# Padding the rows of bf16 weight copies in DRAM, and reordering GpSimd's queue around the output projection

## The diff under test

Each row of `w_bf` in DRAM is made 64 elements (128 bytes) longer; the copies write, and the loads read, the first 4096 elements of each row. In GpSimd's queue the bias of tile 3 goes ahead of the last four copies, and three of these move into the block of the second shared chunk, one after each of the next waits. The first load of a shared chunk thereby comes after one of the four copies and no longer after all.

```diff
-        dram("w_bf", [len(W_BF), P, CHUNK], BF16, kind="Internal")
+        dram("w_bf", [len(W_BF), P, CHUNK + 64], BF16, kind="Internal")
...
-            e.dma_start(out=d["w_bf"][i], in_=src).then_inc(self.pre_sem[i % 3], 16)
+            e.dma_start(out=d["w_bf"][i, :, 0:CHUNK], in_=src).then_inc(self.pre_sem[i % 3], 16)
...
+        biased(3)
+        to_bf16(44)
         e.wait_ge(self.ao_out, 32)
-        for i in range(44, 48):
-            to_bf16(i)
         for f in range(8):
             if f == 1:
-                biased(3)
+                to_bf16(45)
                 biased(4)
+                to_bf16(46)
                 biased(5)
+                to_bf16(47)
                 e.wait_ge(self.tile_out[3], 16)
                 e.wait_ge(self.stt_done, 4)
...
-            e.dma_start(out=self.ring[:, slot * CHUNK:(slot + 1) * CHUNK], in_=d["w_bf"][i]).then_inc(self.ring_bf[slot], 16)
+            e.dma_start(out=self.ring[:, slot * CHUNK:(slot + 1) * CHUNK], in_=d["w_bf"][i, :, 0:CHUNK]).then_inc(self.ring_bf[slot], 16)
```

## The computation

```python
x = x + attn(layernorm(x))        # latent q and kv, rotary halves, 16 heads, out @ Wo.T + bo
x = x + ffn(layernorm(x))
# ffn: h = rmsnorm(x); top 2 of 8 experts per token, weights normalised
#   moe = sum over the 2 experts of w * ((silu(h @ w_gate) * (h @ w_up)) @ w_down)
#   sh  = (silu(h @ sw_gate) * (h @ sw_up)) @ sw_down
#   return moe + sh
```

## Where the time went without the edit

| What | Value |
|---|---|
| median of three runs | 1586.64 us |
| the profiled execution: its own time | 1594.52 us |
| the profiled execution: span, slowest of 8 cores | 1593.0 us |
| spans of the cores | 1573.2 to 1593.0 us |
| busy TensorE / VectorE / ScalarE / GpSimd | 1371.1 / 484.6 / 601.6 / 329.4 us |
| chain that ended last: TensorE / DMA | 57% / 20% |
| chain: stores of x tiles to `base_d` | 4% |
| chain: loads of `w_bf` into the ring | 2% |

### One profiled run, no edit

One profiled execution on the slowest core, in us unless ns is written; L12 is line 12 of the kernel. 1 busy time (PEld: TensorE's weight loads), 2 busy tenths in 40 slices (PEclk: granted clock), 3 DMA queues, 4 the chain that ended last, 5 costly groups with the idle time before them and its releaser, 6 DMA issues.

```text
span 1593.0 us, 29976 instructions; the slowest of 8 cores (1573.2 to 1593.0 us)
## 1 busy us (share of the span) xinstructions
PE 1371.1 (86%) x9574; PEld 811.9 (51%) x9693; DVE 484.6 (30%) x1003; ACT 601.6 (38%) x848; POOL 329.4 (21%) x401
## 2 busy tenths in 40 slices
PE   1787886998889989949799799999999999988792
PEld 1344222465556655524344487777777774433341
DVE  5574278711111113426330132111111110131324
ACT  4445675098879984312210142111111112212120
POOL 2000267000001011022241010000000004464473
PEclk9999899999999999979899999999999999999996
DMA  9977779999999999988989999899999999999997
GB/s 224 225 160 103 80 81 106 115 108 109 107 108 188 180 114 121 131 141 229 226 188 209 180 170 188 150 187 193 202 193 185 185 320 305 321 301 306 297 286 253
DMA packets 61418, 297.64 MB, mean 187 GB/s; under 512 B 12120, under 2 KB 16216, under 8 KB 41568
## 3 DMA queue, kind: packets, MB, share of 16 engines
q0 software_dynamic: 38672, 182.39, 71.4%
q1 hardware_dynamic: 19296, 101.72, 21.0%
q10 hardware_dynamic: 3312, 11.61, 2.1%
HBM read 382.06 MB, written 101.74 MB: 304 GB/s over the span
## 4 chain that ended last, share of the span: by engine, by line
PE 57%; DMA 20%; issue 7%; DVE 6%; ACT 4%; another core or an unknown queue 3%; POOL 2%; SPq 0%; DVEq 0%; ACTq 0%; POOLq 0%
PE PS L1308 23%; PE PS L1143 7%; PE PS L1163 7%; PE PS L1258 4%; PE PS L1056 4%; DMA base_d<-x_t 4%; PE PS L1105 4%; DMA ring<-wgu 3%; DMA g<-eo 3%; DMA ring<-w_bf 2%; DMA out<-bt 2%; PE PS L1085 2%; ACT A_T L698 2%; DMA h_d<-ao 2%
## 5 line engine op out<-in xcount | busy, mean ns | idle before, releaser
L1308 PE MATMUL PS<-ring,hTs 128*128 x2944 | 369.9, 271 | 11.4 <-DMA ring<-wgu 5.9
L1308 PEld LDWEIGHTS PS<-ring,hTs 128*128 128x128 bf16 x2944 | 282.1, 96 | 89.6 <-issue 27.5
L698 ACT ACTIVATE A_T<-PS,ebias 128x1024 bf16<-128x1024 f32 x256 | 263.3, 1113 | 71.8 <-PE PS L1143 70.7
L1163 PEld LDWEIGHTS PS<-V,A_T 128*128 128x128 bf16 x2048 | 139.4, 100 | 74.4 <-issue 24.4
L755 ACT ACTIVATE sg<-PS 128x128 f32<-128x128 f32 x184 | 51.1, 278 | 320.6 <-PE PS L1308 320.6
L1163 PE MATMUL PS<-V,A_T 128*128 128x129 bf16 x2048 | 164.8, 225 | 7.1 <-issue 6.7
L1143 PE MATMUL PS<-q,K 128*128 128x512 bf16 x462 | 145.9, 389 | 23.2 <-issue 16.8
L1308 PE MATMUL PS<-ring,a_sp 128*128 x628 | 154.9, 385 | 9.2 <-DMA ring<-w_bf 6.5
L1013 DVE TENSOR_TENSOR at<-sg,PS 128x128 bf16<-128x128 f32 x184 | 53.0, 288 | 328.0 <-ACT sg L755 328.0
L1193 PE MATMUL PS<-WoT,aoT 128*128 128x512 bf16 x496 | 117.5, 390 | 26.5 <-DVE aoT L882 25.7
L769 ACT ACTIVATE eo_st<-PS 128x512 f32<-128x512 f32 x92 | 54.8, 597 | 188.8 <-DMA eo<-eo_st,eid 103.6
(11 more groups left out here) (195 smaller groups left out, 1353.6 us busy)
## 6 DMA issues: line engine op xcount, KB each, us to landing
ring<-wgu POOLq DMA_DIRECT2D x52, 1024.0 KB, 23.6
ring<-w_bf SPq DMA_DIRECT2D x48, 1024.0 KB, 21.6
w_bf<-wdn POOLq DMA_DIRECT2D x32, 1024.0 KB, 29.3
x_in<-x_full SPq DMA_DIRECT2D x16, 1024.0 KB, 10.8
g<-eo POOLq DMA_DIRECT2D x64, 256.0 KB
w_bf<-wgu POOLq DMA_DIRECT2D x12, 1024.0 KB, 12.8
x_t<-x_full SPq DMA_DIRECT2D x8, 1024.0 KB, 12.0
WoT<-woT POOLq DMA_DIRECT2D x1, 8192.0 KB, 91.4
```

The costliest lines, as they stand in the source:

```text
L698: e.activation(self.A_T[:, third], self.PS[:, half], AF.Exp, bias=self.ebias[:, 0:1], scale=SCL).then_inc(self.exp_out, 1)
L1163: ins = e.matmul(self.PS[:, o0:o0 + 129], self.A_T[:, a0:a0 + P], V[:, v0:v0 + 129], start=False, stop=(kc == 15 and qc % 2 == 1))
L1308: ins = e.matmul(out, stat, self.ring_bytes[:, bass.ds(at + first, 2 * width)].bitcast(BF16), **flags)
```

## On the chip

About level: a run takes 0.49% less time than it did.

With the change the kernel takes 1577.63 us, the median of 20 runs, against 1586.66 us before in as many: a ratio of 0.9951, with a 95% interval of 0.9936 to 0.9967. That is 0.5% faster, nearly to the microsecond what was forecast. The traces say something else about the reasons.

What follows compares the result with a forecast made beforehand. The prediction took the output projection to be bound by a chain of stores and loads of x. It summed 1586.6 - 9 (order) - 0.5 (padding) to about 1577 us, with 1566 to 1588 holding it 8 times in 10.

Steps and rivals of the forecast that it cites:

- this stretch is bound by the chain: Output projection, 633.9 to 743.0 us: tile 4 of x loads only after tile 0 is stored, and so on; little else waited for.
- the copies stretch its stores: Output projection: copies to bf16 make the stores of tiles 0 and 1 cost 50.0 and 32.6 us, against 11.7 and 12.4.
- the new order of GpSimd's queue starts the bias of tile 6 some 9 us earlier: End of the output projection's chain: 17 us gained, 8 lost; everything behind the bias of tile 6 follows some 9 us earlier.
- the store of tile 0: First store of the chain: still held up by copies in flight and the first shared chunk, its end left near 684 us.
- that of tile 1: Second store of the chain: meets hardly any copy, falls from 32.6 to about 15 us, 17 gained.
- The store of tile 2: Third store of the chain: it and the next each meet one copy, priced at 16 us rather than 12, 8 lost together.
- the sentence that the padding changes no number or size of transfers: Padded rows of `w_bf`: transfers keep number and size; only reads in the down stage could gain, at most 6.5 us.
- its price of 0 to 1 us: Gain taken for the padding, from TensorE's waits in the down stage; 0.5 us in the sum.
- The feared way to the other side: Stores of tiles 2 and 3 stretched to 32.6 us each, 41 lost against 17 gained: 1611 us; slower by over 0.5%: 0.08.

## Review

### Why the time was right and the reasons only half

What sets the time. The output projection goes through eight tiles of x in four buffers, so a later tile is loaded only once an earlier one has been stored. This chain of stores and loads ends, for what follows, with GpSimd adding the bias to tile 6. Beside it run copies of weights to bf16, which GpSimd issues on a DMA queue of its own.

The main cause of the gain, in the kernel as changed, is the size of the copies' packets. The padding made each copy 128 packets of 8 KB where it was 32 of 32 KB, and by that attention took 272.5 us in place of 303.2, so that the chain began at 602 us, not 637 (medians of the eight cores, as all such marks here where no core is named). But the copies are not done any sooner: the last one landed at 721 us and not at 701, and the chain waits beside them. From its first store to the bias of tile 6 it took 122 us in place of 97. So of the 35 us some 8 were left, the bias of tile 6 started at 726 us and not at 734, and the time fell by 0.5%. That the copies hold the chain is shown by taking the last four away from there: the bias of tile 6 then started at 690 us and the kernel took 0.9855 of the time before. In the kernel before, the same four copies taken away, it started at 694 us. (The profiled executions show the last store 15 us earlier with the change, more than the time gained; but the one of before was long, 8 us over its median.)

The prediction held that this stretch is bound by the chain, that the copies stretch its stores, and that the new order of GpSimd's queue starts the bias of tile 6 some 9 us earlier. In the main this was right: with the order alone, without padding, the kernel took 1576.7 us (0.9951), and the bias of tile 6 started at 728 us, 6 earlier. The place of the gain was wrong. The prediction left the store of tile 0 as it was and shortened that of tile 1 from 32.6 to about 15 us. But 32.6 us was the value of one core; on the other seven this store took 14 to 26 us, 22 by the median of all, and it took 22 with the order alone. It is the store of tile 0 that shrank there, from 50 to 22 us: GpSimd, which now had to add the bias to tile 3 first, waited 28 us for that tile's load and issued no copy meanwhile. The store of tile 2 took 28.5 us, where 16 had been forecast. In the changed kernel itself the store of tile 1 took 32 to 33 us on every core.

The step that failed is the sentence that the padding changes no number or size of transfers, and its price of 0 to 1 us. It changed both (43280 packets on the queue against 38672), and took TensorE's stalls of over 1.5 us in attention from 18 us to none. That the size of the packets does it, and not the padding, is shown from both sides: rows copied in another order, unpadded but in packets of 8 KB, give attention, first store and time as the padding does (272.6 us, 604 us, 0.9955); padding with packets of 32 KB gives nothing (301.8 us, 634 us, 1.0041).

That the sum came out to the microsecond is therefore in part luck: one of its terms was off by far, and only because the two gains don't add did this not show. With the padding alone the ratio was 0.9956, with the order alone 0.9951, with both 0.9951. The traces show why. With the order alone the gain comes from GpSimd's wait for tile 3, a pause of the copies. With packets of 8 KB the load of tile 3 was issued earlier, took 20 us in place of 38 and was there before GpSimd asked for it; the pause was gone on every core, and with it the gain of the order. That both ways end at nearly the same time is not explained by one full resource: the DMA engines were busy 0.99 of the time from the first store to the bias of tile 6 with the whole change, but 0.89 with the order alone.

The feared way to the other side was that the two late copies stretch the stores of tiles 2 and 3 to some 33 us. In the changed kernel these stores took 40.8 and 27.0 us on the slowest core; but with the padding alone, where no copy was moved behind them, they took about as long (43.0 and 24.0 us by the median; 40.5 and 26.5 with both parts). So the late copies are not what stretched them, and it cost nothing net because the chain had begun so early. With the order alone the two stores took 28.5 and 18.6 us where they had taken 9.4 and 10.7: there part of it came, and the shorter store of tile 0 outweighed it.

### What to carry to other kernels

Before pricing a change of layout at nothing, see from the packet counts into how many packets a transfer is cut: here contiguous rows joined, and other queues, that of TensorE's instructions too, waited beside the long packets. A gain ahead of a stretch that another stream fills was kept only when that stream went elsewhere, and there it cost again: of 37 us won by moving four copies, some 15 were left, since TensorE then waited 23.5 us for weights in the sparse experts. Two changes that act on the same stretch need not add. Where one part of a change alone yields the whole, look next for what it takes from the other part. And read a row on all cores before pricing it: the store that was to shrink from 32.6 us took 22 by the median.

### What the runs showed of the hardware that was not expected

Long packets of one queue starve an engine of instructions. By the packet records from 330 to 560 us on the slowest core, a 32 KB packet of a copy took 4.79 us in the median (525 packets) and an 8 KB packet 1.14 us (2139 packets). The instruction queue moved blocks of 16 KB (96 packets, 1.57 MB). All six of TensorE's stalls of over 1.5 us in the kernel before ended 1.0 to 1.6 us after such a block had landed: blocks that landed at 377.06, 392.48, 406.73, 447.10, 475.46 and 574.53 us, work again at 378.54, 393.53, 408.28, 448.48, 476.83 and 575.81. On all eight cores it is 55 of 55 such stalls, 0.9 to 1.6 us after a block, and the blocks come only every 14 us. With 8 KB packets there are no fewer blocks and not one such stall. So what TensorE waited for was, by these times, its next block of instructions, and the size of the copies' packets makes the wait. The blocks themselves took no longer than with short packets (1.12 against 1.26 us, medians of the cores), so the delay lies ahead of them; that a block stands behind a long packet on its DMA engine is argued, for the records don't say on which engine a packet ran.

The Trainium skill, "Runtime: NRT & Kernel Launch", section "Instruction fetch mechanics", says that an engine's instructions are streamed in blocks of 16 KiB through a DMA queue of the engine's own, and that the cost of a new block is mostly hidden. The size agrees with the 96 packets here; hidden it was not, with 18 us of TensorE's stalls in 250 us (median of the cores).

What the other queues get also follows the packets. Beside the copies, at most three at a time in both kernels, the store of tile 0, 1 MB on SyncE's queue, took 50.4 us before and 19.7 after, and the load of tile 3 took 38.8 and 20.2 (medians), while a copy took 31 us and then 34. Packets of 8 KB without padding gave 20.2 and 19.9 us, padding with packets of 32 KB 53.3 and 39.0. The Trainium skill, "DMA: Bandwidth & Descriptors", section "Queues, rings and completion order", says that a DMA engine goes round the queues that have work and drains a whole packet of one before it turns to the next; these numbers agree with that, if the packets of the trace are those that the page means, which no run here shows.
